# Casting the gelu results to their 16-bit upper parts on two engines instead of one

## What was changed

ScalarE casts only the upper half of the step's four gelu results (the third and fourth). VectorE casts the first and second, after waiting for the first two gelus of the step, with a semaphore of its own (`d_hhf`); then it waits for both halves and subtracts as before. Layer 2 waits for both halves.

```diff
 def layer2(s):
     e = s % E
+    pe.wait_ge(d_hhf, s + 1)
     pe.wait_ge(d_hhi, s + 1)
...
 # ScalarE, after the four gelus of step s
 act.wait_ge(d_g, HC * (s + 1))
-act.activation(hhi[s % 3], hid[s % 3], ACT.Copy).then_inc(d_hhi, 1)
+act.activation(hhi[s % 3][:, HC // 2:, :], hid[s % 3][:, HC // 2:, :], ACT.Copy).then_inc(d_hhi, 1)
...
 # VectorE
 def split_h(s):
-    dve.wait_ge(d_hhi, s + 1)
     if s >= 3:
         dve.wait_ge(d_l2, s - 2)
+    dve.wait_ge(d_g, HC * s + HC // 2)
+    dve.tensor_copy(hhi[s % 3][:, 0:HC // 2, :], hid[s % 3][:, 0:HC // 2, :]).then_inc(d_hhf, 1)
+    dve.wait_ge(d_hhf, s + 1)
+    dve.wait_ge(d_hhi, s + 1)
     if s < STEPS - 1:
         dve.tensor_tensor(hlo[s % 3], hid[s % 3], hhi[s % 3], ALU.subtract).then_inc(d_hlo, 1)
```

More of the change, by code:

```diff
@@ L231, in build @@
             "d_b2a"))
-        d_l1, d_g, d_hhi, d_hlo, d_l2, d_comb = map(sem, ("d_l1", "d_g", "d_hhi", "d_hlo", "d_l2", "d_comb"))
+        d_l1, d_g, d_hhf, d_hhi, d_hlo, d_l2, d_comb = map(sem, ("d_l1", "d_g", "d_hhf", "d_hhi", "d_hlo", "d_l2", "d_comb"))
         def result(s, i):
```

## What the kernel has to compute

```python
gates = softmax(x @ Wg + bg)
g = gates * mask_of_top_2(gates)
g = g / sum(abs(g))
h = einsum('btd,edh->bteh', x, W1) + b1       # D=128, E=8, H=512
h = gelu(h)                                   # exact gelu
eo = einsum('bteh,ehd->bted', h, W2) + b2
return einsum('bte,btd->btd', g, eo)          # eo per expert
```

## Where the time went without the edit

| what | value |
|---|---|
| time, median of 3 runs | 133.59 us (132.81 to 133.66) |
| profiled execution, its own time | 133.44 us |
| its span (slowest core; all cores 130.3 to 131.7) | 131.6 us |
| granted TensorE clock, all cores | 1.000 |
| PE busy | 120.6 us, 92% |
| DVE busy | 96.7 us, 73% |
| ACT busy | 104.8 us, 80% |
| POOL busy | 71.3 us, 54% |
| chain that ended last | PE 57%, POOL 17%, DVE 9%, ACT 7%, issue 5%, DMA 3% |

### Its profile

The page is one execution under the profiler, slowest core; times in us unless marked ns, Lnnn a source line. Parts: engine busy times, 40 slices in busy tenths (PEclk is TensorE's granted clock), DMA queues, the critical chain, the costliest instruction groups (busy, mean ns, idle before and its releaser), DMA issues.

```text
span 131.6 us, 3290 instructions; the slowest of 8 cores (130.3 to 131.7 us)
## 1 busy us (share of the span) xinstructions
PE 120.6 (92%) x1166; PEld 93.7 (71%) x1166; DVE 96.7 (73%) x283; ACT 104.8 (80%) x296; POOL 71.3 (54%) x92
## 2 busy tenths in 40 slices
PE   6947999779989999899999869999999999999992
PEld 2424644346346687788988749999899999989992
DVE  0698999487561798668867984579978896656783
ACT  4138996889787884999999965799989999988950
POOL 0097588899549974889999892056990000000000
PEclk9999999999999999999999999999999999999999
DMA  3892089899600000000000000000000000100001
GB/s 105 219 279 112 0 184 251 248 352 322 247 1 0 2 5 0 0 0 7 0 2 0 5 0 0 5 0 0 5 0 0 5 2 0 45 2 0 5 0 40
DMA packets 4352, 8.07 MB, mean 61 GB/s; under 512 B 616, under 2 KB 1392, under 8 KB 4336
## 3 DMA queue, kind: packets, MB, share of 16 engines
q1 hardware_dynamic: 4336, 7.86, 20.1%
HBM read 7.60 MB, written 0.26 MB: 60 GB/s over the span
## 4 chain that ended last, share of the span: by engine, by line
PE 57%; POOL 17%; DVE 9%; ACT 7%; issue 5%; DMA 3%; DVEq 0%; POOLq 0%
POOL pr L394 7%; PE ps L669 6%; PE ps L625 5%; PE ps L670 5%; PE ps L671 5%; PE ps L627 5%; PE ps L626 5%; DVE xn L1006 4%; PE ps L520 4%; PE ps L577 3%; PE ps L619 3%; PE ps L546 3%; DMA x_res<-x 3%; ACT pr L895 2%; DVE nmax L1139 2%
## 5 line engine op out<-in xcount | busy, mean ns | idle before, releaser
L895 ACT ACTIVATE pr<-ps,nmax 128x128 f32<-128x128 f32 x64 | 22.8, 387 | 3.5 <-DVE nmax L1139 3.5
L394 POOL TENSOR_TENSOR pr<-pr,prec 128x512 f32<-128x512 f32 x16 | 16.6, 1040 | 5.2 <-DVE prec L1147 5.0
L951 ACT ACTIVATE kT<-ps,cols_sb 128x256 f32<-128x256 f32 x44 | 17.3, 475 | 2.7 <-PE ps L627 2.6
L1249 DVE TENSOR_TENSOR kT<-kT 128x1024 f16<-128x1024 f32 x10 | 13.6, 1363 | 6.8 <-ACT kT L965 6.8
L625 PE MATMUL ps<-xhi,w1hi 128*128 128x256 f16 x64 | 17.5, 273 | 0.0
L627 PE MATMUL ps<-xhi,w1lo 128*128 128x256 f16 x64 | 17.4, 273 | 0.0
L626 PE MATMUL ps<-xlo,w1hi 128*128 128x256 f16 x64 | 17.4, 273 | 0.0
L669 PE MATMUL ps<-w2hi,kT 128*128 128x128 f16 x88 | 15.3, 219 | 0.1
L1139 DVE TENSOR_REDUCE nmax<-ps 128x4 f32<-128x512 f32 x16 | 10.9, 680 | 6.1 <-PE ps L577 5.8
L670 PE MATMUL ps<-w2lo,kT 128*128 128x128 f16 x88 | 15.3, 219 | 0.0
L671 PE MATMUL ps<-w2hi,kT 128*128 128x128 f16 x88 | 15.3, 219 | 0.0
(11 more groups left out here) (161 smaller groups left out, 338.5 us busy)
## 6 DMA issues: line engine op xcount, KB each, us to landing
w1raw<-w SPq DMA_DIRECT2D x8, 256.0 KB, 8.3
w2raw<-w SPq DMA_DIRECT2D x8, 256.0 KB, 10.2
wk_sb<-wk SPq DMA_DIRECT2D x1, 512.0 KB, 6.2
wv_sb<-wv SPq DMA_DIRECT2D x1, 512.0 KB, 8.5
wq_sb<-wq SPq DMA_DIRECT2D x1, 512.0 KB, 8.5
wo_sb<-wo SPq DMA_DIRECT2D x1, 512.0 KB, 11.0
wa_sb<-wa SPq DMA_DIRECT2D x2, 192.0 KB, 5.0
rows_sb<-rows SPq DMA_DIRECT2D x1, 320.0 KB, 7.7
```

The source lines that it names most:

```text
L394: pool.tensor_tensor(pv, pv, prec[:, u % 4, :].unsqueeze(2).to_broadcast([P, 4, P]), ALU.mult).then_inc(c_norm, 1)
L895: ins = act.activation(blk(pr[:, u % 4, :], a), blk(bank(u % 4), a), ACT.Exp, scale=-1.0, bias=nmax[:, u % 4, a:a + 1], accum_out=psums[:, ...
L951: act.activation(hid[s % 3][:, c, :], bank(L1[c])[:, 0:HALF], ACT.Gelu, scale=1.0 / W1SCALE, bias=cols[:, C_MB1 + k:C_MB1 + k + 1]).then_i ...
```

## Measured

Run time went up by 1.0%.

| | before | after |
|---|---|---|
| time, median of 5 runs | 133.59 us (lowest 132.81) | 135.09 us (lowest 134.82) |
| ratio of the times | | 1.0101, 95% interval 1.0058 to 1.0144 |
| core 7: span | 131.7 us | 132.6 us |
| core 7: from the first matmul of layer 1 of step 2 to the first of layer 2 of step 15 | 41.35 us (86.40 to 127.75) | 42.74 us (86.01 to 128.75) |
| TensorE's step ahead of layer 1 of step 8 (start of one matmul to start of the next; 0.06 us where nothing waits) | 0.18 us | 1.11 us |

The kernel became about 1% slower. The medians are of all runs and the ratios of fast ones alone, which after the change leave out two of five (136.87 us, the profiled one, and 149.49 us, both with a lower granted clock on some cores). By the ratio the kernel takes 134.94 us.

A forecast was written before the change was run, and what follows sets the result against it. The prediction took TensorE to set the pace in the expert stage, with only the last step's VectorE cast adding time: 133.59 + 0.5 = 134.1 us, range 133.3 to 134.9 us.

The forecast's parts named there:

- The last step: Step 15: VectorE's half cast stands behind step 13's combination, moving subtraction, last 24 matmuls and combinations back about 0.5 us.
- The price: One VectorE cast of 128x512 in the last step: estimated 0.35 to 0.68 us from SBUF, say 0.5 us with semaphore step.
- They fit; the matmuls stay where they are: Steps before the last: VectorE's extra casts, about half a microsecond each, fit its idle 0.3 to 1.4 us in most steps.
- The strongest way to a slower time: Steps 1 and 2: cast meets GpSimd's splitting, layer 2 late, about 1 us more, 135.2 us; slower by over 1%: 0.10.
- the gain side: ScalarE's earlier cast end would have to release matmuls, and no row shows one waiting; chance 0.03 faster by over 1%.

## Looking back

### Why the prediction was wrong

**The main cause.** The kernel is 1.35 us slower by the ratio (1.0101 of 133.59 us), with an interval from 0.8 to 1.9 us; the trace shows 1.39 us between the first matmul of layer 1 of step 2 and the first of layer 2 of step 15. Of these, 0.93 us are a pause of TensorE ahead of layer 1 of step 8, where it waits for the low part of the second pair's x. VectorE writes that low part, and the new casts stand ahead of it in VectorE's order. There TensorE stepped 0.18 us from one matmul to the next before the change and 1.11 us after it, where 0.06 us is normal. With the split of that x (the low part and a copy of x) issued ahead of the cast of step 6, and nothing else altered, this step fell to 0.05 us and the kernel took 133.86 us against 133.81 us before. The other 0.46 us are in the last step.

**The last step: right.** The prediction said that VectorE's half of the cast would stand behind the combination of step 13, so that ScalarE's earlier end is of no use and the end moves back by one cast, about 0.5 us. The cast took 0.42 us, and TensorE's pause grew from 0.34 to 0.80 us. With step 15 alone cast whole by ScalarE the pause returned to 0.33 us and the expert part shortened by 0.48 us. The price, estimated between 0.35 and 0.68 us from a copy of the same size out of PSUM (0.684 us), was at the lower end: 0.42 us for the cast, 0.46 us for the pause. The Trainium skill, "VectorE: DVE Perf Modes", section "Mode 2×_2P — use both read ports for one tensor", has copies with source and result in SBUF make two results per cycle and not those from PSUM; 0.42 us against 0.68 us agrees.

**"They fit; the matmuls stay where they are": the step that failed.** The prediction compared a cast of half a microsecond with idle times of VectorE of 0.3 to 1.4 us "in most steps", and looked at whether the low parts of the gelu results come in time for layer 2. They did, in every step but the last: with the casts of steps 7 to 14 alone on VectorE the kernel took 133.66 us against 133.81 us, no difference. From this the prediction put the cost of all casts but the last at nothing. Two things were left out, and so the sum lacked a term of 0.93 us, two thirds of the loss.

- Not only the low parts leave VectorE. At the change of pairs it also writes the low part of x, behind the subtraction of step 6 and the combination of step 4. Before the change this was the one place where TensorE, going on from layer 2 to layer 1, stepped 0.18 us instead of 0.05 or 0.06 us: there was no slack. The waits view of the kernel before has no row for it, and in that of the kernel after it stands as "issue", not as a wait for VectorE.
- Idle time counts only where it stands. In steps 2, 4 and 8 VectorE had none ahead of its subtraction, and in steps 3, 7 and 10 only 0.26 to 0.34 us, less than a cast. Steps 7, 8 and 10 cost nothing all the same, as the run with the casts of steps 7 to 14 alone shows; step 4 had the low part of x behind it. There, before the change, the combination of 95.17 us was followed by the subtraction of 95.69 us, which took 1.69 us rather than the 1.23 us of other steps. The cast put there took 0.89 us rather than 0.42 us, and the subtraction then 2.07 us. With step 4's cast alone given back to ScalarE the pause fell from 1.11 to 0.26 us; the other fifteen casts stayed on VectorE.

**GpSimd: the right mechanism in the wrong place.** The strongest way to a slower time was said to be a VectorE cast that meets GpSimd's splitting in steps 1 and 2 and makes layer 2 late, about 1 us, for 135.2 us in all (its own terms add up to 135.1 us). Steps 1 and 2 did no harm: VectorE's subtraction took 1.51 and 2.06 us there, but TensorE's steps ahead of layer 2 of steps 1 and 2 were 0.22 and 0.64 us both before and after the change. The meeting that mattered was in step 4, and it made layer 1 late; so it is luck that this rival's time lies close to the measured one, though the stretching itself was foreseen. When GpSimd subtracted only 8 of 512 columns for the last expert, the cast of step 4 took 0.41 us, the subtraction 1.22 us, the pause vanished (0.05 us), and the kernel took 134.06 us against 133.72 us. The durations read as waits for GpSimd's end: GpSimd's first subtraction ended at 95.92 us and the cast at 96.20 us; its second ended at 97.22 us and VectorE's subtraction at 98.31 us, 1.09 us later. In step 2 the same two distances are 0.29 and 1.09 us. Each distance is 0.13 or 0.14 us less than the instruction takes alone (0.42 and 1.23 us). The Trainium skill, "SBUF — State Buffer", section "Who interferes with whom", has a cast between SBUF tiles, and a two-input operation while GpSimd reads, share a pair of ports with GpSimd, where the second to come waits until the first is done; these ends, and the run without nearly all of GpSimd's work, agree.

**The range and the gain side.** The forecast was 134.1 us, with a range up to 134.9 us; with the missing 0.93 us it would have been 135.0 us, against a measured 135.09 us (134.94 us by the ratio). The direction was forecast rightly, by one of the two pauses. That halving ScalarE's cast brings nothing was right: ScalarE's busy time fell from 104.4 to 98.2 us on core 7, and its waits for TensorE on `kT` rose from 1.0 to 4.8 us.

### What to carry to other kernels

Before work is moved onto an engine that executes in order, list everything that it hands to the engine that sets the pace, not only the result that the work belongs to, and look for the handover that is already just in time: here a step of 0.18 us instead of 0.06 us between two matmuls was the warning. Price the work at each place in the order by the idle time there and by what runs beside it; the same cast cost nothing in eight steps, 0.46 us in the last and, with GpSimd at work, 0.85 of 0.93 us in step 4. If the work has to be there, issue the just-in-time result ahead of it.

### What the runs showed of the hardware

An f32 to f16 cast of 128x512 inside SBUF took VectorE 0.42 us when alone and 0.86 to 0.90 us when GpSimd was subtracting between SBUF tiles; a subtraction of 128x1024 took 1.23 us alone and 1.51 to 2.15 us with GpSimd scaling or subtracting. The wait stood inside the duration of the row and not as idle time ahead of it. GpSimd waited likewise: its subtraction of 128x512 for the last expert took 1.34 us after the change, and 2.14 us before it, where VectorE's subtraction had begun first. ScalarE took 0.63 us for 128x512 and 1.06 us for 128x1024, so halving its cast saved it 0.43 us, not half.
